# Set-up loads in another order, and the exponentials of two heads in one ScalarE instruction over two neighbouring PSUM banks

## The edit

Exponentials: two heads are one ScalarE instruction over two neighbouring banks, and their semaphore counts once. Bank choice for such a pair looks at two neighbours. Set-up: the layer-0 query and key biases are loaded first on ScalarE's queue and waited for alone; `b1`, the layer-1 biases and the router's weights are loaded in step 2. The raw feed-forward weights are loaded a step later, behind the next context, and their eight maxima are taken in three steps instead of four, beginning a step later. Two GpSimd constants come later, and the second half of the first values comes earlier. Tail: statistics, normalisation and turn of a layer-1 feed-forward come a step earlier. Each output tile is stored in two halves.

```diff
@@ half_at
-            if r is not None and s == slots[half_]:
+            if r is not None and s == (2 if (first, r) == (VAL, 0) else slots[half_]):
@@ stage_at (and the same in the loops of sync, vector and gpsimd)
-        r = ffn_at(t, F_TURN, -1)
+        r = ffn_at(t, F_TURN, -2)
@@ turn_tables
-        bank, before, last, late = {}, {}, {}, []
+        bank, before, last, late, count = {}, {}, {}, [], {"act": 0, "dve": 0}
...
-                    at = min(range(RING_TAIL if t >= TAIL else RING if narrow(t) else RING_WIDE), key=lambda i: empty_at[i])
+                    ring = RING_TAIL if t >= TAIL else RING if narrow(t) else RING_WIDE
+                    if key[0] == "e" and key[-1] % 2 == 0:
+                        at = min(range(ring - 1), key=lambda i: max(empty_at[i:i + 2]))
+                    elif key[0] == "e":
+                        at = at + 1
+                    else:
+                        at = min(range(ring), key=lambda i: empty_at[i])
...
-                    drained[eng][key] = len(drained[eng])
+                    second = key[0] == "e" and key[-1] % 2 == 1
+                    drained[eng][key] = count[eng] - 1 if second else count[eng]
+                    count[eng] += 0 if second else 1
@@ XSEQ
-                  + [(TAIL - 2 + r - B, ("f", r)) for r in range(B, RUNS)])
+                  + [(TAIL - 3 + r - B, ("f", r)) for r in range(B, RUNS)])
@@ sync
+            def load_small():
+                (b1 of both layers, bqk of layer 1, rwraw and rb: the same loads as below)
...
-            def store(r):
-                sp.wait_ge(yout, 2 * (r + 1))
-                sp.dma_start(outt[:, rows_of(r):rows_of(r) + TB, :], x_sb[:, rows_of(r):rows_of(r) + TB, :]).then_inc(stored, 16)
+            def store(r, half_):
+                rows = slice(rows_of(r) + 2 * half_, rows_of(r) + 2 * half_ + 2)
+                sp.wait_ge(yout, 2 * r + half_ + 1)
+                sp.dma_start(outt[:, rows, :], x_sb[:, rows, :]).then_inc(stored, 16)
...
-            for l in range(2):
-                sp.dma_start(b1[:, l, :], ins["b1"][l].rearrange("(m p) -> p m", p=P),
-                             allow_slow_non_contiguous=True).then_inc(b1_in, 16)
-            sp.dma_start(rwraw[:, :, :], ins["rw"].rearrange("(k p) c -> p k c", p=P)).then_inc(rw_in, 16)
-            sp.dma_start(rb[:, :], ins["rb"].rearrange("(p o) -> p o", o=1)).then_inc(rw_in, 16)
...
-                if t in W_AT:
-                    load_w(W_AT.index(t))
                 if t == 2:
                     load_wq(1)
+                    load_small()
                 r = at_step(t, PROJ - 1)
                 if r is not None and r > 0:
                     load_c(r)
+                if t - 1 in W_AT:
+                    load_w(W_AT.index(t - 1))
@@ scalar
-            def exponential(g, kt, j):
-                e = TB * g + kt
-                act.wait_ge(kfilled, KF["e", g, kt, j] + 1)
+            def exponentials(g, kt, pair):
+                e, j = TB * g + kt, 2 * pair
+                act.wait_ge(kfilled, KF["e", g, kt, j + 1] + 1)
                 need(act, pvd, e - 2, e - 2)
-                act.activation(probs[:, e % 3, j, :], ps[:, BANK["e", g, kt, j], :], ACT.Exp, scale=1.0 / DH**0.5).then_inc(kdrained, 1)
+                bank = BANK["e", g, kt, j]
+                act.activation(probs[:, e % 3, j:j + 2, :], ps[:, bank:bank + 2, :], ACT.Exp, scale=1.0 / DH**0.5).then_inc(kdrained, 1)
...
+            act.dma_start(bqk[:, 0, 1:4:2], ins["bk"][0].rearrange("(m p) -> p m", p=P),
+                          allow_slow_non_contiguous=True).then_inc(bqk_in[0], 16)
+            act.dma_start(bqk[:, 0, 0:4:2], ins["bq"][0].rearrange("(m p) -> p m", p=P),
+                          allow_slow_non_contiguous=True).then_inc(bqk_in[0], 16)
             act.dma_start(wk[:, :, :], ins["wk"][0].rearrange("(k p) c -> p k c", p=P)).then_inc(wk_in, 16)
             act.dma_start(cT[:, :, :], ctxT[:, :, 0:S]).then_inc(c_in, 16)
-            (the four loads of bqk, both layers)
...
-            act.wait_ge(bqk_in, 16 * 4)
+            act.wait_ge(bqk_in[0], 32)
@@ vector
-                        if 1 <= t - W_AT[l] <= 4 and s in (3, 7):
-                            weight_maxima(l, 2 * (t - W_AT[l] - 1) + s // 4)
+                        j = 3 * (t - W_AT[l] - 2) + s // 3
+                        if 2 <= t - W_AT[l] <= 4 and s in (1, 3, 7) and j < 8:
+                            weight_maxima(l, j)
...
-                    r = ffn_at(t, F_STATS, -2)
+                    r = ffn_at(t, F_STATS, -3)
@@ gpsimd
-                    if t == TURN and s == 0:
+                    if t == PROJ and s == 2:
                         constants_third()
                         value_ones(0)
```

More of the change, by code:

```diff
@@ L355, in merged @@
         ps_t = ps[:, :, :].rearrange("p r (t d) -> p r t d", t=2)
-        wq_in, wk_in, wv_in, wo_in, bqk_in = sem("wq_in"), sem("wk_in"), sem("wv_in"), sem("wo_in"), sem("bqk_in")
+        wq_in, wk_in, wv_in, wo_in, bqk_in = sem("wq_in"), sem("wk_in"), sem("wv_in"), sem("wo_in"), [sem("bqk_in0"), sem("bqk_in1")]
         bv_in, bo_in, b2_in, b1_in, rw_in, m_in = sem("bv_in"), sem("bo_in"), sem("b2_in"), sem("b1_in"), sem("rw_in"), sem("m_in")
@@ L475, in rows_in @@
                                  img[n % 2].rearrange("k (t a) r c -> a r (k t) c", a=2)[a]).then_inc(stk[n % 2], 16)
+            def load_small():
+                for l in range(2):
+                    sp.dma_start(b1[:, l, :], ins["b1"][l].rearrange("(m p) -> p m", p=P),
+                                 allow_slow_non_contiguous=True).then_inc(b1_in, 16)
+                sp.dma_start(bqk[:, 1, 0:4:2], ins["bq"][1].rearrange("(m p) -> p m", p=P),
+                             allow_slow_non_contiguous=True).then_inc(bqk_in[1], 16)
+                sp.dma_start(bqk[:, 1, 1:4:2], ins["bk"][1].rearrange("(m p) -> p m", p=P),
+                             allow_slow_non_contiguous=True).then_inc(bqk_in[1], 16)
+                sp.dma_start(rwraw[:, :, :], ins["rw"].rearrange("(k p) c -> p k c", p=P)).then_inc(rw_in, 16)
+                sp.dma_start(rb[:, :], ins["rb"].rearrange("(p o) -> p o", o=1)).then_inc(rw_in, 16)
             def first_keys_in():
@@ L574, in _ @@
                     if r is not None and r >= B:
-                        store(r)
-            sp.wait_ge(stored, 16 * B)
+                        store(r, 0)
+                        store(r, 1)
+            sp.wait_ge(stored, 32 * B)
         @block.tensor
@@ L855, in projected @@
                 need(act, qlo, u, u)
+                if (r, m, kind) == (B, 0, 0):
+                    act.wait_ge(bqk_in[1], 32)
                 bias = bqk[:, layer_of(r), 2 * m + kind:2 * m + kind + 1]
@@ L933, in _ @@
                     if g is not None:
-                        for a in range(2):
-                            exponential(g, s // 2, 2 * (s % 2) + a)
+                        exponentials(g, s // 2, s % 2)
                     u = 8 * t + s - 1
```

## What the kernel has to compute

```python
x = x + xattn(layernorm(x), ctx, mask)       # layer 0: softmax(q k^T / 4) v, 16 heads, then w_O
x = x + routed_ffn(layernorm(x))             # 16 blocks of 64 hidden columns, the top 4 of each token kept, relu
x = x + xattn(layernorm(x), ctx)             # layer 1, without a mask
x = x + gelu_ffn(layernorm(x))               # w2 @ gelu(w1 x + b1) + b2
```

## Baseline

| | |
|---|---|
| timed runs | 1300.64 us median (1298.36 to 1302.42) |
| profiled execution | 1301.51 us, span 1299.8 us |
| busy: TensorE, VectorE | 1204.0 us (93%), 865.3 us (67%) |
| busy: ScalarE, GpSimd | 777.3 us (60%), 659.9 us (51%) |
| mean granted TensorE clock | 0.98 of full speed |
| TensorE idle in 160 to 1100 us | 52.7 us of 940 us (busy 887.3) |
| largest item of ScalarE | 1024 exponentials, 550.8 us |

### One profiled run, no edit

How to read it: one execution, slowest core, us unless ns; L and a number is a source line. 1 busy time by engine, 2 the same in 40 slices (tenths; PEclk the granted TensorE clock), 3 DMA queues, 4 the chain that set the end, 5 groups by cost and what they waited for, 6 DMA issues and landing times. The chain is left out here.

```text
span 1299.8 us, 21945 instructions
## 1 busy us (share of the span) xinstructions
PE 1204.0 (93%) x7442; PEld 473.9 (36%) x7491; DVE 865.3 (67%) x1651; ACT 777.3 (60%) x1429; POOL 659.9 (51%) x745
## 2 busy tenths in 40 slices
PE   4899989999999999999999999999999998899998
PEld 1222223333333333333334333322232222466665
DVE  4888867767566665756657565678788787345453
ACT  1176756655656556555565655667767678655554
POOL 7626974646555465564545543357562310554450
PEclk8699989999999999999999999999999999999999
DMA  6653456342434425333352432536445351122121
GB/s 175 162 123 105 123 124 171 111 108 74 112 72 97 107 64 122 83 95 91 81 124 54 117 69 77 113 88 140 111 120 135 90 127 55 51 51 65 34 69 45
DMA packets 167761, 127.84 MB, mean 98 GB/s; under 512 B 83936, under 2 KB 146144, under 8 KB 167648
## 3 DMA queue, kind: packets, MB, share of 16 engines
q1 hardware_dynamic: 154752, 108.58, 35.0%
q10 hardware_dynamic: 12896, 17.84, 4.3%
HBM read 63.21 MB, written 46.66 MB: 85 GB/s over the span
## 5 line engine op out<-in xcount | busy, mean ns | idle before, releaser
L968 DVE TENSOR_REDUCE nmax<-ps 128x1 bf16<-128x512 f32 x1024 | 651.6, 686 | 309.8 <-PE ps L604 307.8
L838 ACT ACTIVATE probs<-ps 128x512 f32<-128x512 f32 x1024 | 550.8, 596 | 394.2 <-PE ps L619 393.3
L633 PE MATMUL ps_o<-probs,v_sb 128*32 128x512 f32 x2048 | 275.0, 607 | 10.2 <-ACT oraw L868 5.8
L604 PE MATMUL ps<-stack 48*128 48x512 f16 x1024 | 221.2, 387 | 17.9 <-DMA stack<-img 8.7
L619 PE MATMUL ps<-stack 49*128 49x512 f16 x1024 | 205.6, 388 | 21.6 <-ACT probs L838 9.1
L747 PE MATMUL ps<-w,hT 128*128 128x256 f16 x1536 | 206.8, 274 | 4.8 <-DVE x_sb L1023 4.8
L729 PE MATMUL ps<-xfT,w 128*128 128x512 f16 x768 | 188.9, 383 | 7.3 <-DMA xfT<-xh 3.9
L619 PEld LDWEIGHTS ps<-stack 49*128 49x128 f16 x1024 | 50.0, 93 | 334.7 <-issue 131.2
L747 PEld LDWEIGHTS ps<-w,hT 128*128 128x128 f16 x1536 | 136.7, 98 | 88.7 <-issue 58.0
L1015 DVE SCALAR_TENSOR_TENSOR hT<-h,up,hT 128x512 f16<-128x512 f32 x64 | 65.3, 1021 | 91.8 <-ACT hT L899 91.8
L1308 POOL CAST hT<-h 128x512 f16<-128x512 f32 x64 | 39.1, 611 | 145.2 <-ACT h L891 145.2
(11 more groups left out here) (113 smaller groups left out, 1068.9 us busy)
## 6 DMA issues: line engine op xcount, KB each, us to landing
img<-qhl SPq DMA_DIRECT2D x192, 128.0 KB
stack<-img SPq DMA_DIRECT2D x62, 384.0 KB, 5.9
oscr<-oraw ACTq DMA_DIRECT2D x64, 256.0 KB, 3.2
rbc<-rscr SPq DMA_DIRECT2D x32, 256.0 KB
num<-oscr SPq DMA_DIRECT2D x32, 256.0 KB
cT<-in_ctx SPq DMA_DIRECT2D x15, 512.0 KB, 3.7
x_sb<-in_x SPq DMA_DIRECT2D x8, 512.0 KB, 4.6
out<-x_sb SPq DMA_DIRECT2D x8, 512.0 KB, 3.8
```

The costliest lines, as they stand in the source:

```text
L604: last = pe.matmul(out_ap, stack[rows, q, qt * P:(qt + 1) * P], stack[rows, k, :], start=True, stop=not masked)
L633: last = pe.matmul(ps_o[32 * j:32 * (j + 1), :], v_sb[:, r % 2, kt * H + (g % TB) * G + j, :], probs[:, n % 3, j, :], start=(kt == 0), sto ...
L838: act.activation(probs[:, e % 3, j, :], ps[:, BANK["e", g, kt, j], :], ACT.Exp, scale=1.0 / DH**0.5).then_inc(kdrained, 1)
L968: dve.tensor_reduce(nmax[:, g % 2, c:c + 1], ps[:, BANK["s", g, qt, pair, a], :], AX_X, ALU.max).then_inc(qdrained, 1)
```

## Forecast, written ahead of the run

The prediction took TensorE, busy for 1204 of 1299.8 us, as the bound, so only its remaining waits could pay. It summed 1300.6 - 3 - 2 - 3 - 0.5 to about 1292 us, range 1278 to 1306.

## Timing with the edit

Run time went up by 3.0%.

The changed kernel takes 1340.46 us (1338.34 to 1340.65) against 1300.56 us (the three runs of the table before and one more): ratio 1.0297, interval [1.0278, 1.0316], slower by about 40 us. The forecast of 1292 us, range 1278 to 1306, missed on the wrong side. TensorE is busy as long as before (1203.4 us against 1204.0), so what is lost is time in which TensorE is idle.

What follows compares the result with a forecast made beforehand.

Steps and rivals of the forecast that it cites:

- I count 3 us of that as gained: Paired exponentials: of TensorE's 9.1 + 4.2 us of waits for exponentials, 3 us were to be gained.
- The strongest way to slower: Bank ring: pairs hold two neighbouring banks; one 0.4 us TensorE wait in 64 steps, 26 us, about 1318 us; slower 0.22.
- The wide instruction at about 1.05 us: ScalarE's exponentials: one of 1024 columns takes about 1.05 us against 1.19 for two, some 70 us less work, nearly all off the path.
- The set-up, 2 us gained: Kernel start: earlier biases and first queries gain 2 us, though the context's load is issued after two bias loads.
- The later load of the raw weights, 0: Feed-forward weights: load and the maxima reading it move a step later together, so the stall moves and 0 us is gained.
- The tail, 3 + 0.5 us gained: Kernel end: earlier turned input of the last feed-forward gains 3 of 3.9 us of waits; last store in halves 0.5 us.

## Review

### Why the prediction was wrong

The main cause: a wide exponential gives both banks of a pair back only at its end, and small products were already scheduled onto the bank of the pair's first head, close behind it. For 55 of them this is the very slot in which that head's scores are computed; above all it is the max row, the product that turns a step's row maxima, in 32 steps. Before, that bank was free in time for nearly all of them (eight waits, 4.0 us); now TensorE, the engine that bounds the kernel, waits about 0.6 us on each, 35.1 us in all. Another 17.6 us are 36 query scores that follow the first head of the pair of the slot before. With everything else of the change kept and the pair as two instructions that signal separately, the kernel took 1306.36 us; with two instructions that signal once, at the end, 1344.19 us; as changed, 1340.46 us.

- *"I count 3 us of that as gained" (TensorE's waits for exponentials).* This is the step that failed. Those waits rose from 17.8 us (of which it had read 9.1 + 4.2) to 60.4 us. The text had said that a pair empties its first bank some 0.4 us later, but took this only as a reason to gain less, not as a new wait. It did not ask which product takes that first bank next, and how soon.
- *The strongest way to slower, 26 us by one wait of 0.4 us a step, 1318 us.* Right in kind, too small, and given a chance of 0.22. The joint release was the mechanism. It costs one wait of about 0.6 us in 32 steps, three more in each of seven runs of the routed feed-forward, and some 0.5 us in 36 query scores; 12 key scores wait 7.7 us more. The need for two neighbouring banks, named beside it, was not the cause: with the same banks and separate signals the waits for exponentials were 10.9 us.
- *The wide instruction at about 1.05 us, some 70 us less ScalarE work.* The duration was right (1023 ns), the saving was not: the exponentials' busy time fell by 30.3 us, from 550.8 to 520.5. Two single ones in a row took 1.09 us in the trace before, not 2 x 596 ns. The Trainium skill, "ScalarE: Activation LUTs", section "What ACT_TABLE_LOAD costs", says that back-to-back ACTIVATEs overlap by about 93 ns; the trace agrees, with 0.10 us (2 x 0.596 - 1.09).
- *The set-up, 2 us gained.* No gain shows. The first key eviction no longer waits for a bias, but the context, issued behind the two bias loads (at 2.44 us instead of 1.32), landed 11.2 us after its issue instead of 7.9 and let TensorE start at 13.76 us instead of 9.31. An x load that moved up from 15.82 to 6.03 us may be what slowed it; this was not isolated. The two rows after the change:

```profile
13.76 3.44 PE L688 MATMUL ps<-cT,wk 128*128 128x512 f32 x4 [13.76 <-DMA cT<-in_ctx]
...
17.30 0.69 ACT L883 ACTIVATE q<-ps,bqk 128x512 f32<-128x512 f32 x1 [12.61 <-PE ps L688]
```

  The 3.2 us by which ScalarE's first copy of a max row was late were all but gone at the second (62.20 us against 61.99).
- *The later load of the raw weights, 0.* For the first feed-forward's weights hardly a loss shows: the fifth copy of a max row, behind their maxima, comes 0.4 us late (101.51 us against 101.14). For the second's the load stands behind the next context, whose own wait holds the queue until 240.64 us, so VectorE waits 3.3 us for it and the step is 5.3 us longer than before (22.8 against 17.5). With separate signals for the two banks it is 3.8 us longer. Loading it earlier removed the stall without a measurable gain in the total.
- *The tail, 3 + 0.5 us gained.* Right in kind, and the gain was larger: from the last max row to the end it is 193.2 us against 199.6, 6.4 us less. Of these, 4.2 are idle time of TensorE, near the forecast, with the wait of 3.9 us for a turned input gone and the end 0.7 us nearer to the last matmul (5.0 us against 5.7). The forecast had no term for the other 2.2 us, shorter busy time. Before, the granted clock was 0.60 in the 4 us behind an idle stretch of 3.2 us, and twelve matmuls took 4.45 us there, where six of the same kind took 1.47 soon after; without that idle stretch the clock stays at 1.00.

Of the 39.1 us between the two profiled spans, 45.5 us are lost by the last max row and 6.4 us won in the tail. With separate signals the last max row is 10.4 us late instead of 45.5, so about 35 of the 45.5 us go with the joint release: some 26 in the steps in which the ring has five banks and 9 in the steps with seven behind them. Of the 10.4 us, 3.8 fall in the step with the second weights and 6.5 are spread over the later steps; what makes these, the rule of neighbouring banks or something else, was not isolated, and the cause of this rest stays open.

### What to carry to other kernels

Fusing two instructions of a consumer also fuses their releases. Before counting what the engine saves, look up who fills the first buffer next, and compare that time with the new release: here the next product came 1.16 us into the slot before the change, and the new release comes at 1.48. In this kernel, where the producer bounds the time and the ring had no idle buffer in those slots, an engine that worked less but released later lost 35 us. What the engine saves is read from back-to-back pairs in the timeline, not from twice the mean of one.

### What the runs showed of the hardware that was not expected

Two exponentials of 128x512 in a row took 1.08 to 1.09 us and one of 128x1024 over two banks 1.02 us, so one instruction over two neighbouring PSUM banks saved only 0.06 us a pair, 30.3 us over 512 pairs.
